# A transformer block with a sparse expert layer: another order of the merged stage, a pipelined shared expert, and expert weights split early

**Profiler page.** One profiled execution on the slowest core, in us unless ns is written; L12 is line 12 of the kernel. 1 busy time (PEld: TensorE's weight loads), 2 busy tenths in 40 slices (PEclk: granted clock), 3 DMA queues, 4 the chain that ended last, 5 costly groups with the idle time before them and its releaser, 6 DMA issues. The chain is left out here.

```text
span 1170.2 us, 23449 instructions
## 1 busy us (share of the span) xinstructions
PE 1024.7 (88%) x8450; PEld 664.2 (57%) x8450; DVE 669.0 (57%) x1146; ACT 463.5 (40%) x705; POOL 519.4 (44%) x522
## 2 busy tenths in 40 slices
PE   3986888999899998999986566699999999999995
PEld 2443555665566665666553234466666666666663
DVE  6748786888776777556855533244444443333332
ACT  2454575655445544444421111233343342322221
POOL 4245575644466665655564445033223322333223
PEclk9988998999899999999998799799999999999998
DMA  9001322443445454445558678398998987666654
GB/s 330 13 10 64 109 97 85 127 111 125 125 139 164 150 142 126 149 129 154 147 191 261 204 240 268 84 154 148 141 163 144 142 158 126 96 107 106 104 93 54
DMA packets 184040, 160.31 MB, mean 137 GB/s; under 512 B 133494, under 2 KB 134009, under 8 KB 183804
## 3 DMA queue, kind: packets, MB, share of 16 engines
q1 hardware_dynamic: 161904, 106.65, 36.0%
q0 software_dynamic: 20192, 50.80, 20.0%
q10 hardware_dynamic: 1836, 1.36, 0.4%
HBM read 61.30 MB, written 68.64 MB: 111 GB/s over the span
## 5 line engine op out<-in xcount | busy, mean ns | idle before, releaser
L371 PE MATMUL psum<-arena 128*128 128x256 f16 (+2 forms) x3960 | 690.0, 334 | 62.9 <-DVE arena L1048 35.3
L371 PEld LDWEIGHTS psum<-arena 128*128 128x128 f16 (+1 forms) x3960 | 386.1, 99 | 331.0 <-issue 49.5
L1359 POOL DMA_INDIRECT out<-arena x78 | 125.6, 1611 | 313.6 <-DVE arena L1389 305.7
L1375 DVE CAST arena<-arena 128x512 f16<-128x512 f32 x78 | 33.3, 427 | 157.1 <-ACT arena L1329 157.1
L1340 ACT ACTIVATE arena<-arena 128x512 f32 x78 | 56.2, 722 | 147.7 <-DVE arena L1389 147.6
L1389 DVE SCALAR_TENSOR_TENSOR arena<-psum,arena 128x512 f32<-128x512 f32 x78 | 58.6, 751 | 96.0 <-PE psum L371 88.8
L1182 PE MATMUL psum<-arena 128*128 128x128 f16 x1536 | 112.8, 225 | 0.0
L1329 ACT ACTIVATE arena<-psum,small 128x256 f32<-128x256 f32 x156 | 65.6, 471 | 111.6 <-PE psum L371 111.6
L1182 PEld LDWEIGHTS psum<-arena 128*128 128x128 f16 x1536 | 90.2, 100 | 9.1
L621 POOL TENSOR_TENSOR arena<-arena 128x1024 f16<-128x1024 f32 x32 | 67.9, 2123 | 26.6 <-ACT arena L508 26.6
L615 POOL TENSOR_SCALAR small<-small 128x1 f32<-128x1 f32 x55 | 18.9, 344 | 135.6 <-DVE small L1019 102.0
(11 more groups left out here) (174 smaller groups left out, 1288.1 us busy)
## 6 DMA issues: line engine op xcount, KB each, us to landing
arena<-in_ffn_w SPq DMA_DIRECT2D x72, 256.0 KB, 4.2
xrows<-arena SPq DMA_DIRECT2D x32, 512.0 KB, 2.9
arena<-in_x SPq DMA_DIRECT2D x56, 256.0 KB, 4.0
arena<-xrows SPq DMA_DIRECT2D x32, 256.0 KB, 4.4
out<-arena SPq DMA_DIRECT2D x32, 256.0 KB, 2.5
arena<-xrows POOLq DMA_DIRECT2D x32, 256.0 KB, 3.7
arena<-in_down_b SPq DMA_DIRECT2D x1, 2304.0 KB, 12.1
arena<-in_x SPq DMA_DIRECT2D x2, 1024.0 KB, 8.4
```

The costliest lines, as they stand in the source:

```text
L371: last = eng.matmul(dst, lhs(a, k), rhs(c, k), start=(n == 0), stop=(n == 3 * KB - 1))
L1359: pool.indirect_dma_start(out=out[:, :], out_offset=bass.IndirectOffsetOnAxis(ap=slot_meta[:, n % NMETA, u, 0:1].bitcast(U32), axis=0), in ...
```

**Old kernel.**

| what | value |
|---|---|
| three timed runs | 1180.13 us median, 1175.19 to 1182.62 |
| profiled execution | 1171.96 us, its span 1170.2 us, granted clock 0.961 |
| PE, DVE, POOL, ACT busy of the span | 88%, 57%, 44%, 40% |
| 390 to 420 us, in the merged stage | PE 30.00, DVE 24.40, ACT 14.62, POOL 18.31 busy; DMA share 0.54 |
| 660 to 690 us, in the drain | PE 19.64, DVE 11.23, ACT 4.31, POOL 11.06 busy; DMA share 0.69 |
| 690 to 720 us, in the drain | PE 18.77, DVE 11.29, ACT 5.57, POOL 20.02 busy; DMA share 0.94 |
| 750 to 1140 us, routed slots | PE 28.6 to 30.0 of every 30 us |

**Computes.**

```
x = x + xattn(layernorm(x), ctx)        # scores*tau + delta, softmax, @ V, @ Wo.T + bo
n = layernorm(x)
shared = silu(n @ sh_up_w + sh_up_b) @ sh_down_w + sh_down_b
w, i   = top_k(softmax(n @ gate_w.T), 2);  w = w / w.sum()
routed = sum over the two experts e of w_e * (silu(n @ up_w[e] + up_b[e]) @ down_w[e] + down_b[e])
out = x + shared + routed
```

**Patch.** The shared expert's bias no longer comes from four small matmuls but from four ACT operations on PSUM ahead of the tanh. From s = 23 (DRAIN) on its PSUM bank rotates over four banks and its down projection is issued one step after its up projection. All 72 weight chunks are split in steps 0 to 35, two a step: one by DVE, one by POOL, and ACT makes the high halves and a scaled copy. Two of the nine places stay in SBUF; the split halves of the seven others are stored to DRAM and fetched whole in steps 28 to 38. On PE the scores come before the q projection in three of four merged steps (in one of four before), and in steps 0 to 9 the attention output is turned in a bank of its own. The softmax, weighing and placing of the routing are spread over more steps, and many buffers lie elsewhere.

```diff
-CHUNKS_AT = {**{i: (i,) for i in range(EARLY * CHUNKS)}, **{34 + i: (16 + 2 * i, 17 + 2 * i) for i in range(8)}}
+CHUNKS_AT = {i: (2 * i, 2 * i + 1) for i in range(PLACES * CHUNKS // 2)}
+FETCHED_AT = {28: (1, 2), 31: (3,), 34: (4, 5, 6), 38: (7,)}
+DRAIN = TILES + 1 - LAG
+FFN_BANKS = (6, 0, 1, 7)
+def ffn_bank(s):
+    return 7 if s < DRAIN else FFN_BANKS[(s - DRAIN) % 4]
...
 # SP, each step
+                    for c in CHUNKS_AT.get(T, ()):
+                        store_chunk(c)
...
 # ACT, each step
+                    for c in CHUNKS_AT.get(T, ()):
...
+                        hi, _ = chunk_parts(c)
+                        last = act.activation(hi, wstage[:, c % 2, :], ACT.Copy, scale=WSCALE)
+                        if c % 2:
+                            last = act.activation(wstage[:, c % 2, :], wstage[:, c % 2, :], ACT.Copy, scale=WSCALE)
+                        last.then_inc(wst_hi, 1)
...
                     if tile_of(s):
+                        bank = psum[:, ffn_bank(s), :]
                         act.wait_ge(up_done, s + 1)
-                        act.wait_ge(down_done, s)
-                        act.activation(tanh_f, ffn_ps, ACT.Tanh, scale=0.5 / WSCALE).then_inc(tanh_done, 1)
...
+                        for m in range(KB):
+                            cols = slice(m * P, (m + 1) * P)
+                            last = act.activation(bank[:, cols], bank[:, cols], ACT.Identity, bias=upb16[:, m:m + 1])
+                        last.then_inc(biased, 1)
...
+                        act.activation(tanh_f, bank, ACT.Tanh, scale=0.5 / WSCALE).then_inc(tanh_done, 1)
...
 # POOL, each step
+                    for c in CHUNKS_AT.get(T, ()):
+                        if c % 2:
+                            pool.wait_ge(wst_hi, c + 1)
+                            hi, lo = chunk_parts(c)
+                            pool.tensor_tensor(lo, wstage[:, c % 2, :], hi, ALU.subtract).then_inc(pool_split, 1)
...
 # PE, up_shared
-                    pe.wait_ge(y_done, s)
+                    if s < DRAIN:
+                        pe.wait_ge(oT_ready if s == 0 else y_done, LAG if s == 0 else s)
...
+                    else:
+                        pe.wait_ge(y_done, s - 3)
...
-                        pe.matmul(ffn_ps[:, cols], upb3[:, cols], ones3, start=True, stop=False)
...
 # PE, each step
-                    if T % 4 == 3:
+                    scores_early = T % 4 == 3 or (T >= LAG and T % 4 != 2)
+                    if scores_early:
                         next_scores(T + 2)
...
-                    if T % 4 != 3:
+                    if not scores_early:
                         next_scores(T + 2)
-                    if tile_of(s):
-                        pe.wait_ge(hidden_split, s + 1)
...
+                    if tile_of(s) and s < DRAIN:
+                        down_shared(s)
+                    elif tile_of(s - 1) and s > DRAIN:
+                        down_shared(s - 1)
...
 # PE, second block
-                    weights_there(n)
```

More of the change, by code:

```diff
@@ L56 @@
 EPS = 1e-5
-EARLY = 2
 CHUNKS = 2 * KB
@@ L65, with chunk_home @@
 PRODUCTS = ((HI, HI), (HI, LO), (LO, HI))
-GROUPS = ((0, 8, 10), (8, 8, 18), (16, 8, 26), (24, 4, 30), (28, 4, 33))
+GROUPS = ((0, 8), (8, 8), (16, 8), (24, 4), (28, 4))
 TG = 8
[L70 to L75, removed]
-CHUNKS_AT = {**{i: (i,) for i in range(EARLY * CHUNKS)}, **{34 + i: (16 + 2 * i, 17 + 2 * i) for i in range(8)}}
-LATE_CHUNKS = 32
-ALL_CHUNKS = PLACES * CHUNKS
+SHIFTED_AT = {10: 0, 18: 1, 26: 2, 30: 3, 33: 4}
+FIRST_AT = {11: 0, 19: 1, 27: 2, 31: 3, 34: 4}
+SECOND_AT = {12: 0, 20: 1, 28: 2, 32: 3, 34: 4}
+WEIGHED_AT = {13: 0, 21: 1, 29: 2, 33: 3, 35: 4}
+PLACED_AT = {14: 0, 22: 1, 30: 2, 33: 3, 35: 4}
+DISPATCH_AT = {**{15 + i: (i,) for i in range(16)}, 31: (16, 17), 32: (18, 19, 20), 33: (21, 22, 23),
+               34: (24, 25, 26, 27), 36: (28, 29, 30, 31)}
+PLACE_ORDER = (0, 8, 1, 2, 3, 4, 5, 6, 7)
+RESIDENT = 2
+CHUNKS_AT = {i: (2 * i, 2 * i + 1) for i in range(PLACES * CHUNKS // 2)}
[4 more added lines that the diff above has]
+    return 7 if s < DRAIN else FFN_BANKS[(s - DRAIN) % 4]
+def chunk_home(c):
+    return PLACE_ORDER[c // CHUNKS], c % CHUNKS // KB, c % KB
 def group_of(tile):
-    return next(g for g, (start, n, _) in enumerate(GROUPS) if start <= tile < start + n)
+    return next(g for g, (start, n) in enumerate(GROUPS) if start <= tile < start + n)
 def build_program(nc, x, ctxT, tau, delta, wqT, wkT, wvT, woT, bq, bk, bv, bo,
-                  gateT, ffn_w, up_b, shup_b, down_b, out):
+                  gateT, ffn_w, up_b, down_b, out):
     ctx = ExitStack()
@@ L97, in build_program @@
         sorted_rows = nc.dram_tensor("sorted_rows", [(JUNK_BLOCK + E) * SB, ROW], F32).ap()
+        split_places = nc.dram_tensor("split_places", [PLACES, P, 4 * KB * D], F16).ap()
         psum = ctx.enter_context(nc.psum_tensor("psum", [P, 8, 512], F32))
         scores_ps = psum[:, 0:2, :].rearrange("p a n -> p (a n)")
-        turn_a_ps, turn_b_ps, first_turn_ps = (psum[:, i, :].bitcast(F16) for i in (2, 3, 6))
+        turn_a_ps, turn_b_ps, first_turn_ps, early_o_ps = (psum[:, i, :].bitcast(F16) for i in (2, 3, 6, 7))
         att_ps = psum[:, 4:6, :].rearrange("p a n -> p (a n)").rearrange("p (r n) -> p r n", r=PAIRS)
@@ L144, in build_program @@
         upb = keep(PLACES * KB)
+        upb16 = keep(KB)
         stat1 = keep(2 * 6).rearrange("p (i c) -> p i c", i=2)
@@ L177, in build_program @@
         assert TB * D <= 4 * H * SK
+        v_f = arena[:, cuts["att"]:cuts["att"] + B * D].rearrange("p (b r n) -> p b r n", b=B, r=PAIRS)
+        xrow = att(2 * XROW).rearrange("p (i n) -> p i n", i=2)
+        assert B * D <= 2 * XROW
+        oT = att(D, F16).rearrange("p (h k t) -> p h k t", h=2, k=KB)
+        xn2 = att(D)
+        nT = att(D, F16).rearrange("p (h k t) -> p h k t", h=2, k=KB)
+        shb_b = att(D)
         assert cuts["att"] <= TOP0, cuts["att"]
@@ L286, in build_program @@
         ends = [rt(1, PAD_E + E).rearrange("p a c -> p (a c)") for _ in range(2)]
-        slot_ge, slot_used = rt(SLOTS, E), rt(SLOTS, E)
+        pad_ge, pad_at = rt(E, 2), rt(E, 2)
+        assert cuts["rt"] <= ARENA, cuts["rt"]
+        cuts["rt"] = FFN0 + PLACES * D
+        counts, slot_ge, slot_used = rt(E, THR), rt(SLOTS, E), rt(SLOTS, E)
         slot_e, slot_start, slot_j, slot_live = (rt(SLOTS, 1) for _ in range(4))
-        pad_ge, pad_at = rt(E, 2), rt(E, 2)
-        assert cuts["rt"] <= FFN0, cuts["rt"]
+        assert cuts["rt"] <= FFN0 + PLACES * D + 2 * D
         def s2(name):
@@ L330, in build_program @@
         wstage_loaded = s2("wstage_loaded")
-        wst_hi, wst_split = sem("wst_hi"), sem("wst_split")
-        eT_landed, up_bias_ready = s2("eT_landed"), sem("up_bias_ready")
+        wst_hi = sem("wst_hi")
+        eT_landed = s2("eT_landed")
         yrow_loaded = [sem(f"yrow_loaded{i}") for i in range(NROW)]
         y_stored = [sem(f"y_stored{i}") for i in range(NROW)]
-        up_done, tanh_done, gated, hhi_done, hidden_split, down_done, y_done = (
-            sem("up_done"), sem("tanh_done"), sem("gated"), sem("hhi_done"), sem("hidden_split"), sem("down_done"),
+        dve_split, pool_split, split_stored = sem("dve_split"), sem("pool_split"), s2("split_stored")
+        place_fetched = [sem(f"place_fetched{p}") for p in range(PLACES)]
+        up_done, biased, tanh_done, gated, hhi_done, hidden_split, down_done, y_done = (
+            sem("up_done"), sem("biased"), sem("tanh_done"), sem("gated"), sem("hhi_done"), sem("hidden_split"), sem("down_done"),
             sem("y_done"))
+        up_scaled = sem("up_scaled")
         sc_loaded, scattered = s2("sc_loaded"), s2("scattered")
@@ L353, in tile_of, with wait_split, chunk_parts @@
             return 0 <= i < TILES
+        def wait_split(eng, c):
+            eng.wait_ge((dve_split, pool_split)[c % 2], c // 2 + 1)
+        def chunk_parts(c):
+            place, half, k = chunk_home(c)
+            if c // CHUNKS < RESIDENT:
+                return weights[:, place, half, HI, k, :], weights[:, place, half, LO, k, :]
+            return wsplit[:, c % 2, HI, :], wsplit[:, c % 2, LO, :]
         def turn_parts(eng, dst, src_hi_lo):
@@ L404, in load_chunk, with store_chunk @@
                     if c >= 2:
-                        sp.wait_ge(wst_split, c - 1)
-                    sp.dma_start(wstage[:, c % 2, :],
-                                 ffn_w[c // CHUNKS, c % CHUNKS // KB, (c % KB) * P:(c % KB + 1) * P, :]
+                        wait_split(sp, c - 2)
+                    place, half, k = chunk_home(c)
+                    sp.dma_start(wstage[:, c % 2, :], ffn_w[place, half, k * P:(k + 1) * P, :]
                                  ).then_inc(wstage_loaded[c % 2], 16)
+                def store_chunk(c):
+                    if c // CHUNKS >= RESIDENT:
+                        wait_split(sp, c)
+                        place, half, k = chunk_home(c)
```

(134 more changed lines are left out.)

136 lines of the change are left out of this document (55 added, 81 removed).

**Forecast.** PE's own work was taken to bound the merged stage and routed slots, the chain of shared tiles the drain. The sum was 1180 - 25 - 30 - 8 = 1117 us, 8 times in 10 between 1085 and 1150.

**Outcome.** Run time went up by 5.0%.

The changed kernel takes 1238.58 us (1237.72 to 1240.93, four runs) against 1179.78 us (1175.19 to 1182.62) before: a ratio of 1.0505, 95% interval 1.0469 to 1.0542. It is slower by 5%, and the prediction of 1117 us was wrong in its direction.

What follows compares the result with a forecast made beforehand.

Steps and rivals of the forecast that it cites:

- The merged stage gains 25 us: Merged stage, where PE is busy: 19 us of bias matmuls leave PE and about 6 us of waits go, 25 us.
- The drain gains about 30 us: Drain: four banks and a late down projection remove at best 50 of 58 us; DMA traffic limits this to about 30.
- Some 12 MB of added traffic: Drain: fetches of split places and last stores add about 12 MB net, some 35 us at the software queue's rate.
- The order of scores and q projection moves nothing: Merged stage: the new order moves nothing where PE never idles; it was given no gain.
- The strongest way to slower: ACT's extra work, about 3 us on PE's path in 32 steps: 96 us cost, about 1213 us; slower by over 1%: 0.06.
- Early steps and slots gain 8 us: Early steps and routed slots: 8 us gained; the slots, some 400 us of PE's work, stay but for small gaps.

**Why the prediction was wrong.**

The main cause: the change moves the splitting of all expert weights ahead of the routed slots and sends the halves through DRAM, and this work and traffic cost more than everything else gave back. With the loads, splits, stores and fetches left out of all 56 weight chunks that go through DRAM the changed kernel took 1167.9 us instead of 1238.6; with the stores and fetches alone left out, 1197.2. Beside it stands a second cause in the same drain: SP's in-order queue, where the load of the next tile now waits for the sum of an earlier one. With that load put ahead of the store alone the kernel took 1211.0 us. The two overlap: stores and fetches left out and the load put ahead gave 1180.5 us, the time before the change (1179.8, and 1182.6 on that chip). These runs leave work out; how much of it would come back if it were done between the slots again was not run.

- **The merged stage gains 25 us, from the bias matmuls that go and from shorter waits.** Wrong in sign: from the attention sum of tile 9 to that of tile 31 it took 425.0 us against 389.4. The step that failed was to count only what PE no longer does. PE's busy time stayed (368.9 against 369.1 us) although 20.0 us of bias matmuls went, while the granted clock fell from 0.98 to 0.93, and PE's idle time grew from 20.3 to 56.1 us: its waits for the split hidden values went from 5.7 to 26.6 us, for the previous tile's sum from 14.2 to 19.8, for q from ACT from 0.2 to 8.7. ACT was busy 56.6 us longer in the stage, POOL 23.1 and DVE 18.2, all of them in-order engines that PE waits for. Leaving out stores and fetches brought 8.9 us back, leaving out loading and splitting 15.4 us more. The remaining 11.3 us were not separated: the bias on ACT and the spread routing are still there, and so is a wait of 18.2 us for the hidden values. They are also not far above the 7.8 us by which the profiled execution before was faster than its median.
- **The drain gains about 30 us: four banks and a late down projection remove most of 58 us of PE's bias matmuls and waits.** It lost 54.5 us. Two steps failed. First, PE's waits were taken for the path's. Before the change the routed slots already waited for POOL: its last scatter went out at 722.4 us, its drain instruction at the end of the block took until 736.8, and the first sorted rows were loaded at 738.0, where the shared expert alone would have held them until 736.7 (an estimate: 4.1 us after its last sum, as in the changed kernel). With the shared expert really pipelined (the 56 chunks left out and the load put ahead of the store, last sum at 685.7 us) POOL still held the rows until 735.9, and the drain was 155.7 us against 148.4 before. There were no 50 us to gain. Second, the new loop was not followed through SP. The late down projection puts the sum of tile s-1 behind the up projection of tile s, and SP stores that sum before it issues the load of tile s+1; so load, up, down and sum follow each other, 13.5 to 14.7 us a tile in the undisturbed turns against 10.3 us before.
- **Some 12 MB of added traffic, 35 us of it, cut the drain's gain from 50 us to 30.** The 35 us were about right, partly by luck: leaving out stores and fetches brought 41.4 us, 30.7 of them in the drain, and SP's waits at the stores went with them. The step failed in that the traffic was set against a gain that did not exist. Three fetches and the broadcast of the down biases, 8.6 MB, were started within 7 us, and in the 30 us from 660 us on PE did 0.22 us of work while POOL, which waits for each scatter before it reuses a buffer, fell behind too: its last scatter was issued at 762.7 us instead of 722.4 (736.5 without stores and fetches). The Trainium skill's page "DMA: Bandwidth & Descriptors", section "Issuing engines are not separate DMA queues", says that transfers started by different engines run on the same 16 DMA engines and interleave. The trace agrees: the fetches were ACT's and the transposed load was SP's, and it landed 22.5 us after its issue, with a median of 4.6 us in the drain; two scatters of POOL's queue, issued at 663.3 and 664.6 us, landed after 13.0 and 15.7 us, and such scatters took 2.8 us just before.
- **The order of scores and q projection moves nothing.** Right: with the old order the kernel took 1239.6 us against 1238.6. What stands between up and down projection of a tile is the same work in either order.
- **The strongest way to slower: ACT's extra work on PE's path, some 3 us in each of 32 steps, 1213 us in all.** A right place to look in the merged stage, but the wrong size and too narrow. Splitting and loading, on ACT, DVE and POOL together, cost 15.4 us there and not 96; the drain, which was not named at all, lost more.
- **Early steps and slots gain 8 us.** They gained 24.5: 18.3 before the sum of tile 9, where the attention output is turned in a PSUM bank of its own (not tested by itself), and 6.2 in the slots, where 40 chunks had been split before. The 6.2 us are at most what the early splitting gave back there; the slots were full of PE's work already.

**What to carry to other kernels.**

Before counting an engine's idle time as a gain, name every chain that has to end at the same barrier and write down when each one ends; the later one is the limit, here POOL's scatters and the drain instruction behind them, 1.3 us later than the shared expert. When a product is deferred by one step, walk once around the whole ring, the issuing engine's in-order queue included: a load that was ahead of the work can fall behind a store that waits for it. Preparing weights early through DRAM trades hidden work between full slots (6.2 us here) for work and bursts where engines are short of slack (70.7 us here).

**What the runs showed of the hardware.**

A burst of large fetches holds back the transfers of other queues: 8.6 MB were started within 7 us (three fetches on ACT's queue, a broadcast on SP's), and the core moved 372 GB/s in the 30 us from 660 us on. A transposed load of 256 KB on SP's queue landed after 22.5 us, and two scatters on POOL's after 13.0 and 15.7 us, where 2.8 us was the time just before.

The drain instruction with which POOL ends a block is not free: after the routing scatters it took 9.22 us in each of the eight traces, and in four of them (the kernel before, and the runs with the load ahead of the store) the routed slots waited for its end.

Once PE waited in every turn of the drain's ring, it ran all or most of each up projection at the lower of the two levels of 1.2 and 2.4 GHz, and was back at the higher one for the down projection. From 728.97 to 734.06 us, after 8.8 us of waiting, the granted clock was 0.50; in the down projection from 717.43 us it was 1.00. The 48 matmuls of an up projection took 2.84 us at 647 us, where the granted clock was 1.00 and PE had waited 0.4 us, and 4.5 to 5.3 us in the ring from 712 us on, which makes a turn 1.7 to 2.5 us longer.

A DVE instruction can stretch beside POOL. In the changed kernel the normalization on DVE (L1123) took 0.54 and 0.55 us in the two of its 32 executions in which POOL did nothing beside it; in the other 30 POOL subtracted 1,024 columns (L698) and it took 0.84 to 2.35 us, ending some 0.3 us after POOL:

```profile
370.21 2.12 POOL L698 TENSOR_TENSOR arena<-arena 128x1024 f16<-128x1024 f32 x1
370.26 2.35 DVE L1123 TENSOR_SCALAR arena<-arena,small 128x512 f32<-128x512 f32 x1 [0.32 <-POOL small L694]
...
636.01 0.55 DVE L1123 TENSOR_SCALAR arena<-arena,small 128x512 f32<-128x512 f32 x1 [5.79 <-POOL small L694]
```

This is not new: before the change the same pair overlapped as often, and the normalization took up to 1.13 us. In the merged stage it reached 2.35 us three times, an estimated 3.7 us of DVE in all against the median of 1.12; what that costs the stage no run tested.
